# Graph attention layer over sorted edges: a short column and row-by-row stores of the first block's fix rows, on SyncE and ScalarE

## Chip, cores and metric

The kernel runs on one core of a Trainium2 chip. The time is the device time of one execution in microseconds (us); before the change it is 729.79 us, the median of three runs (729.54 to 730.4). Traces come from one profiled execution.

## What is computed

The reference is one layer of a graph network over 100,000 nodes of 32 features and 25,000 edges, sorted by their destination `dst`:

```python
h = jnp.maximum(_layernorm(x, axis=-1), 0.0)
x = x + gnn(h, edge_attr, src, dst)

# gnn(feat, r_feat, ...):
feat_src = (feat @ W2s + b2s).reshape(n, H, F)        # H = 2 heads, F = 32
feat_dst = (feat @ W2d + b2d).reshape(n, H, F)
en, ev = feat_src[src], feat_dst[dst]
e = jnp.sum(leaky_relu(en + ev, 0.2) * attn, axis=-1, keepdims=True)
alpha = softmax of e over the edges with the same dst
msg = jax.nn.softmax(en * r_feat * alpha, axis=-1)
g_sum = jnp.sum(jax.ops.segment_sum(msg, dst, num_segments=n), axis=1)
rst = (feat + g_sum) @ W1 + b1
```

So every node gets `x + relu(ln(x)) @ W1 + b1`, and a node with incoming edges gets the sum of its edges' messages through W1 as well.

## The kernel before, in words

**Node part.** The 100,000 nodes lie on 125 partitions, and are handled in 13 chunks (M), twelve of 4 units and a last one of 2. A chunk is loaded (`move`, line 490), normalized on VectorE and ScalarE (lines 1155 to 1166), transposed and multiplied on TensorE, added to x by VectorE (`node_adds`, line 1174) and stored by ScalarE's queue (`node_store`, line 492). MBEFORE = 2 chunks come ahead of the loop over edge groups, and one chunk goes with each of the next groups.

**Edge part.** Edge e lies on one of 128 partitions. C = 196 columns are two blocks: block 0 has 64 columns (8192 edges, 64 on a partition), block 1 has 132, and its last partition is padded. For a column, GpSimd (POOL) gathers one row of x for each partition by an indirect DMA, for `src` and for `dst` (`gather`, line 568). The columns are worked off in 13 groups (GROUPS: eleven of 16, one of 12, one of 8), each of which waits for its gathers (line 1199). SINGLE = 8: the `src` rows of the last 8 columns are not gathered by POOL but row by row by SyncE, 1024 DMAs of 128 bytes, each with its address read from `single_idx` in loads of 32 values (lines 534 to 539).

**Results of the edges.** Since edges are sorted, the edges of a node are a run, and the last edge of a run holds its sum. Groups of 8 or 12 columns (GROUPS3, 8 in block 0 and 11 in block 1, `third`) give the finished rows in `base`, in units of up to 8 columns (line 1375 counts `s_row` up). Rows are stored over those of the node part, so every such store comes after all node stores. POOL stores a column by one indirect DMA (`store_rows`, line 634); rows that aren't the last of a run go to NOWHERE and are skipped. SyncE stores the first 6 columns row by row (STORED, lines 545 to 553, 768 DMAs), ScalarE the next 3 (ASTORED, `rows_stored`, lines 784 to 791, 384 DMAs, in pieces between its activations). SyncE's part begins when all node stores are done:

```python
            sp.wait_ge(s_row, 1)
            sp.wait_ge(s_row_idx, 16)
            for b in range(XB):
                sp.wait_ge(s_store[b], 32 * len(range(b, M, XB)))
```

The last of these is line 545. The addresses come from `store_idx`, which ScalarE loads (line 828) behind the last node chunk, since it lies over a buffer of the node part.

**Fix rows.** A run that began on an earlier partition and ends on this one needs the sums of the partitions before it. `fix(k)` works out these rows, at most one for a partition and block, and POOL stores them with one indirect DMA a block: block 0's ahead of its first store of block 1, block 1's as its last DMA (`store_fix`). Engines don't wait for each other at the end otherwise; each waits for its own DMAs to land.

The order of work on each engine is the order of the code. POOL does all its 384 gathers, then waits for the node stores, then does 187 + 2 stores. SyncE does its bulk loads, its gathers, its stores. Nothing on POOL or SyncE waits during the gathers but for indices.

Of the kernel before, what the change touches and what calls it, by code (L numbers as in the profile page):

```python
# [5 lines left out]
def gnn_kernel(nc, x, src, dst, edge_attr, W1, b1, W2s, b2s, W2d, b2d, attn, out):  # L6
    fp32, bf16, i32 = mybir.dt.float32, mybir.dt.bfloat16, mybir.dt.int32
    ALU, ACT, AX = mybir.AluOpType, mybir.ActivationFunctionType, mybir.AxisListType
    ds = bass.ds
# [11 lines left out]

    EP = 128
# [7 lines left out]
    LASTROW = E - EDGE0[1] - (EP - 1) * CB  # L30
    PADS = CB - LASTROW
# [3 lines left out]
    SINGLE = 8  # L35
# [10 lines left out]
    assert C % G == 0 and CA % G == 0 and 0 < LASTROW <= CB and EARLY <= G  # L46
# [64 lines left out]
    MBEFORE = 2  # L111
# [10 lines left out]
    r_e = edge_attr.rearrange("e h f -> e (h f)")  # L122

    ctx = ExitStack()
    with ctx:
# [45 lines left out]

        single_idx = sb("single_idx", [1, EP * SINGLE], i32)

        src_far = sb("src_far", [EP, SINGLE], i32)
        scat_far = sb("scat_far", [EP, POOL0], i32)
# [30 lines left out]
        store_idx = sqm[0:1].rearrange("p n f -> p (n f)")[:, 0:EP * POOL0].bitcast(i32)  # L206
# [107 lines left out]
        src_single = nc.dram_tensor("src_single", [EP * SINGLE, 1], i32, kind="Internal").ap()  # L314
        scat_rows = nc.dram_tensor("scat_rows", [EP * POOL0, 1], i32, kind="Internal").ap()
# [20 lines left out]
        s_far = sem("s_far")  # L336
        s_scat_far = sem("s_scat_far")
# [88 lines left out]
        s_fixscat = sem("s_fixscat")  # L426
        s_single_scat = sem("s_single_scat")
# [17 lines left out]
        s_fixed = sem("s_fixed")  # L445
# [6 lines left out]
        def rows_full(k):  # L452
            return ((0, EP, CA),) if k == 0 else ((0, EA, CB), (EA, EP - 1, CB), (EP - 1, EP, LASTROW))

        def gathered(g):
            c0, n = GROUPS[g]
            early = EARLY if g == 0 else 0
            single = SINGLE if g == NG - 1 else 0
            return 16 * (2 * (n - early) - single)

        IDX_DMAS = (1, 3 + (PADS > 0))

        def load_indices(engine, k, tile, of, done):
            c0 = COL0[k]
            for p0, p1, n in rows_full(k):
                e0 = EDGE0[k] + p0 * COLS[k]
                engine.dma_start(tile[p0:p1, c0:c0 + n],
                                 of[e0:e0 + (p1 - p0 - 1) * COLS[k] + n].rearrange("(p c) -> p c", c=n)).then_inc(done[k], 16)
            if k == 1 and PADS:
                engine.dma_start(tile[EP - 1:EP, C - PADS:C], of[0:PADS].rearrange("(p c) -> p c", p=1)).then_inc(done[k], 16)  # L470

        EXT_DMAS = 6
# [20 lines left out]

        block = ctx.enter_context(nc.Block(no_gpsimd_drain=True))

        @block.sync
        def _(sp):
            load_indices(sp, 0, dst_idx, dst, s_dst)

            sp.wait_ge(s_pads, 1)  # L500
            one_row = lambda a, b: dst[a:b].rearrange("(p c) -> p c", p=1)
            sp.dma_start(dst_ext[0:1, 1:CA + 2], one_row(0, CA + 1)).then_inc(s_ext, 16)
            for k, p0, p1 in ((0, 1, EA + 1), (0, EA + 1, EP), (1, 0, EA), (1, EA, EP - 1)):
                n = COLS[k]
                sp.dma_start(dst_ext[p0:p1, EXT0[k]:EXT0[k] + n + 2],
                             bass.AP(tensor=dst.tensor, offset=dst.offset + EDGE0[k] + p0 * n - 1, ap=[[n, p1 - p0], [1, n + 2]])
                             ).then_inc(s_ext, 16)
            sp.dma_start(dst_ext[EP - 1:EP, EXT0[1]:EXT0[1] + LASTROW + 1], one_row(E - LASTROW - 1, E)).then_inc(s_ext, 16)
# [3 lines left out]
            def load_attr(k):  # L512
                for p0, p1, n in rows_full(k):
                    e0 = EDGE0[k] + p0 * COLS[k]
                    sp.dma_start(er[p0:p1, COL0[k]:COL0[k] + n, :],
                                 r_e[e0:e0 + (p1 - p0 - 1) * COLS[k] + n, :].rearrange("(p c) j -> p c j", c=n)
                                 ).then_inc(s_attr[k], 16)
                if k == 1 and PADS:
                    sp.dma_start(er[EP - 1:EP, C - PADS:C, :], r_e[0:PADS, :].rearrange("(p c) j -> p c j", p=1)
                                 ).then_inc(s_attr[1], 16)  # L520
# [4 lines left out]
            load_indices(sp, 1, dst_idx, dst, s_dst)  # L525
            load_attr(0)
            for m in range(1, XB):
                move(sp, m, True)
            load_attr(1)

            sp.wait_ge(s_single_idx, 32)
            for e0 in range(0, EP * SINGLE, AT_ONCE):
                e1 = min(e0 + AT_ONCE, EP * SINGLE)
                _, nodes = nc.values_load_multi_w_load_instructions(
                    single_idx[0:1, e0:e1], engines=[mybir.EngineType.SP], min_val=0, max_val=(N - 1) * ROW_BYTES,
                    skip_runtime_bounds_check_because="src has nodes of x")
# [18 lines left out]
            sp.wait_ge(s_single_scat, 16 * EP * STORED)  # L555

        @block.gpsimd
        def _(pool):
# [22 lines left out]
            with pool.If(flag != 0):  # L581
# [3 lines left out]
                for k in (0, 1):  # L585
                    nc.gpsimd.iota(iota_i[:, block_cols(k)], pattern=[[1, COLS[k]]], base=EDGE0[k], channel_multiplier=COLS[k]
                                   ).then_inc(s_iota, 1)
                nc.gpsimd.iota(iota_o, pattern=[[1, PIECE]], base=0, channel_multiplier=0).then_inc(s_iota, 1)
# [12 lines left out]
                for k in (0, 1):  # L601
                    rows_of = lambda v: v[EDGE0[k]:EDGE0[k] + EP * COLS[k], :].rearrange("(p c) w -> p (c w)", p=EP)
                    nc.gpsimd.dma_start(src_idx[:, block_cols(k)], rows_of(src_sorted)).then_inc(s_reload, 16)
                    nc.gpsimd.dma_start(flat(er[:, block_cols(k), :]), rows_of(attr_sorted)).then_inc(s_reload, 16)
                one = lambda a, b: dst_sorted[a:b, :].rearrange("(p c) w -> p (c w)", p=1)
                nc.gpsimd.dma_start(dst_ext[0:1, 1:CA + 2], one(0, CA + 1)).then_inc(s_reload, 16)
                for k, p0 in ((0, 1), (1, 0)):
                    n = COLS[k]
                    nc.gpsimd.dma_start(dst_ext[p0:p0 + EP - 1, EXT0[k]:EXT0[k] + n + 2],
                                        bass.AP(tensor=dst_sorted.tensor, offset=dst_sorted.offset + EDGE0[k] + p0 * n - 1,  # L610
                                                ap=[[n, EP - 1], [1, n + 2]])).then_inc(s_reload, 16)
                nc.gpsimd.dma_start(dst_ext[EP - 1:EP, EXT0[1]:EXT0[1] + CB + 1], one(EP * C - CB - 1, EP * C)).then_inc(s_reload, 16)
# [24 lines left out]
            def store_fix(k):  # L637

                pool.wait_ge(s_fixs, k + 1)
                store_rows(fix_idx[:, k:k + 1], fix_rows[k][:], s_fixscat)  # L640
# [12 lines left out]
            store_fix(1)  # L653
# [3 lines left out]
            pool.wait_ge(s_fixscat, 32)  # L657

        @block.scalar
        def _(act):  # L660
            load_indices(act, 0, src_idx, src, s_src)
            load_indices(act, 1, src_idx, src, s_src)
# [12 lines left out]
            act.wait_ge(s_far, 1)  # L675
            act.dma_start(src_single.rearrange("(p c) w -> p (c w)", c=SINGLE), src_far[:]).then_inc(s_single_idx, 16)
            act.wait_ge(s_single_idx, 16)
            act.dma_start(single_idx[0:1, 0:EP * SINGLE], src_single.rearrange("(a p) w -> a (p w)", a=1)).then_inc(s_single_idx, 16)
# [92 lines left out]
            act.wait_ge(s_scat_far, 1)  # L771
            for c, n in ((0, STORED), (STORED, ASTORED)):
                act.dma_start(scat_rows[EP * c:EP * (c + n), :].rearrange("(p c) w -> p (c w)", c=n), scat_far[:, c:c + n]
                              ).then_inc(s_scat_dram, 16)

# [19 lines left out]
            for g, (c0, n) in enumerate(GROUPS):  # L795
# [29 lines left out]
                if m == M - 1:  # L825

                    act.wait_ge(s_scat_dram, 32)
# [16 lines left out]
            for _ in stored:  # L844
                pass
            act.wait_ge(s_act_scat, 16 * EP * ASTORED)
# [154 lines left out]
        def _(dve):  # L1001
# [3 lines left out]
            V.memset(dst_ext[96:EP, EXT0[1] + LASTROW:C + 4], NOWHERE).then_inc(s_pads, 1)  # L1005
# [24 lines left out]
            with dve.If(flag != 0):  # L1030
                for k in (0, 1):
                    dve.wait_ge(s_attr[k], 16 * IDX_DMAS[k])
                dve.wait_ge(s_border, 16)
                dve.wait_ge(s_iota, 3)
# [8 lines left out]
                        lambda: V.tensor_scalar(smaller, own_dst, float(N), None, ALU.is_ge),  # L1043
                        lambda: V.scalar_tensor_tensor(place, own_no, -float(E), smaller, ALU.add, ALU.mult))
# [25 lines left out]
                dve.wait_ge(s_reload, 16 * 9)  # L1070
# [13 lines left out]
            V.tensor_scalar(src_far[:], src_idx[:, SINGLE0:C], float(ROW_BYTES), None, ALU.mult).then_inc(s_far, 1)  # L1084
# [5 lines left out]
            real, keep, moved = reset[:], reset_head[:], reset_tail[:]  # L1090
# [404 lines left out]
```

## Time and profile before

| | |
|---|---|
| median of three runs | 729.79 us |
| the profiled execution | 730.42 us |
| its span in the trace | 728.8 us |
| POOL (GpSimd) busy | 549.7 us, 579 instructions |
| VectorE busy | 494.7 us, 790 instructions |
| TensorE matmuls / ScalarE busy | 309.8 / 182.6 us |
| DMA traffic | 42.20 MB, mean 58 GB/s |
| chain that ended last | POOL 48%, issue 20%, VectorE 10% |

The queues of SyncE and ScalarE that issue DMAs (SPq, ACTq in the rows) are not counted as busy. The idle time of a group stands behind the name of what released it; "issue" is time in which the engine waited for nothing that the profile shows.

### The profile page before, as it was taken

Reading aid. Unit: us, or ns where it says so; the run is one execution under the profiler, and the core shown is the slowest. Engines: PE = TensorE matmul, PEld = TensorE weight load, DVE = VectorE, ACT = ScalarE, POOL = GpSimd, SP = SyncE. Lnnn points to the kernel's source line nnn. Section 1 sums busy time; section 2 is a strip of 40 time slices with the busy share of each in tenths; the row PEclk is TensorE's granted clock in tenths of the full one; section 3 lists DMA queues with packets and bytes.
Section 4 is the critical chain, followed back from the end, with each engine's and each line's share of the span. In section 5 each row is a group of like instructions: output and inputs, shape, how many; then the busy total and the mean of one; then the engine's idle time right before and its main releaser. Section 6 shows DMA issues by size and latency. Waiting matters only on the chain.

```text
span 728.8 us, 10319 instructions
## 1 busy us (share of the span) xinstructions
PE 309.8 (43%) x1873; PEld 250.4 (34%) x1873; DVE 494.7 (68%) x790; ACT 182.6 (25%) x278; POOL 549.7 (75%) x579
## 2 busy tenths in 40 slices
PE   0055559562546447370837473765112211112820
PEld 0055347451344336260635353543011100112710
DVE  6844998848868486847787785764876666766540
ACT  2112332212134142423333332432112111131110
POOL 6777777777777777777777777777777777777776
PEclk9996787795768858695768777876655555555555
DMA  5983440432041322222040301110000000000000
GB/s 142 277 162 79 120 126 15 126 72 70 13 106 36 70 71 71 70 70 72 14 128 13 98 15 35 50 41 8 9 10 10 13 14 13 13 12 13 15 13 11
DMA packets 28117, 42.20 MB, mean 58 GB/s; under 512 B 15246, under 2 KB 24542, under 8 KB 24794
## 3 DMA queue, kind: packets, MB, share of 16 engines
q10 hardware_dynamic: 5351, 22.80, 10.5%
q0 software_dynamic: 18336, 8.85, 7.7%
q1 hardware_dynamic: 4364, 9.89, 5.6%
q14 instruction: 51, 0.42, 0.2%
q8 instruction: 15, 0.25, 0.1%
HBM read 26.08 MB, written 16.05 MB: 58 GB/s over the span
## 4 chain that ended last, share of the span: by engine, by line
POOL 48%; issue 20%; DVE 10%; PE 8%; ACTq 8%; ACT 4%; DMA 1%; POOLq 0%; DVEq 0%
POOL ends L568 46%; ACTq L791 7%; PE ps_b L929 2%; POOL out_dram L634 2%; PE ps_en L994 2%; PE ps_te L922 1%; ACT ends L762 1%; PE ps_s L964 1%; ACT ut L768 1%; ACTq L784 1%; DVE ends L1334 1%; DVE fwd L1456 1%; DVE er L1448 1%; DVE er L1324 1%; DVE ps_few L1322 0%
## 5 line engine op out<-in xcount | busy, mean ns | idle before, releaser
L568 POOL DMA_INDIRECT ends<-in_x_dram,dst_idx x196 | 186.3, 951 | 59.8 <-issue 59.8
L634 POOL DMA_INDIRECT out_dram<-ends,scat_idx x187 | 182.8, 977 | 57.1 <-issue 56.5
L568 POOL DMA_INDIRECT ends<-in_x_dram,src_idx x188 | 177.9, 946 | 59.2 <-issue 57.0
L897 PE MATMUL ps_te<-ident,xce 128*128 128x128 f32 x98 | 27.5, 435 | 158.6 <-DVE xce L1209 141.8
L876 PE MATMUL ps_om<-w_blocks,htm 128*125 128x128 f32 x400 | 76.3, 318 | 0.0
L897 PEld LDWEIGHTS ps_te<-ident,xce 128*128 128x128 f32 x98 | 17.5, 217 | 165.8 <-DVE xce L1209 144.2
L922 PE MATMUL ps_te<-ident,ends 128*128 128x128 f32 x49 | 15.7, 394 | 131.6 <-ACT ends L762 126.7
L1174 DVE TENSOR_TENSOR xm<-ps_om,xm 125x512 f32<-125x512 f32 x50 | 33.4, 686 | 51.7 <-PE ps_om L876 51.7
L876 PEld LDWEIGHTS ps_om<-w_blocks,htm 128*125 128x125 f32 x400 | 65.1, 205 | 0.0
L863 PE MATMUL ps_tm<-ident,xcm 125*128 125x125 f32 x200 | 35.4, 306 | 46.9 <-DVE xcm L1166 35.9
L922 PEld LDWEIGHTS ps_te<-ident,ends 128*128 128x128 f32 x49 | 7.3, 189 | 135.7 <-ACT ends L762 129.3
L703 ACT ACTIVATE htm<-ps_tm 128x500 f32<-128x500 f32 x50 | 29.4, 588 | 74.5 <-PE ps_tm L863 74.5
L875 PE MATMUL ps_om<-bias_parts,ones 128*125 128x128 bf16 x200 | 46.2, 231 | 0.0
L863 PEld LDWEIGHTS ps_tm<-ident,xcm 125*128 125x128 f32 x200 | 26.3, 159 | 51.1 <-issue 23.5
L964 PE MATMUL ps_s<-w2s_blocks,hte 128*128 128x256 f32 x98 | 39.4, 494 | 0.0
L964 PE MATMUL ps_s<-w2d_blocks,hte 128*128 128x256 f32 x98 | 38.9, 488 | 0.0
L1375 DVE TENSOR_TENSOR ends<-ps_b,ends 128x256 f32<-128x256 f32 (+1 forms) x30 | 11.2, 374 | 39.8 <-PE ps_b L929 39.8
L719 ACT ACTIVATE small_s<-ps_s 128x512 f32<-128x512 f32 (+1 forms) x25 | 14.7, 589 | 89.9 <-PE ps_s L964 89.9
L1199 DVE TENSOR_REDUCE ps_few<-ends 128x32 f32<-128x1024 f32 (+2 forms) x13 | 15.1, 1160 | 30.8 <-DMA ends<-in_x_dram,dst_idx 30.8
L690 ACT ACTIVATE sqm<-xcm 125x2048 f32<-125x2048 f32 (+1 forms) x13 | 24.0, 1845 | 42.0 <-DVE xcm L1158 42.0
L1161 DVE TENSOR_REDUCE varm<-sqm 125x64 f32<-125x2048 f32 (+1 forms) x13 | 28.6, 2203 | 8.5 <-ACT sqm L690 8.5
L929 PE MATMUL ps_b<-w_blocks,ut 128*128 128x128 f32 x98 | 27.5, 414 | 13.3 <-ACT ut L768 13.3
(204 smaller groups left out, 828.5 us busy)
## 6 DMA issues: line engine op xcount, KB each, us to landing
ends<-in_x_dram SPq DMA_DIRECT2D x1024, 0.1 KB
out_dram<-ends SPq DMA_DIRECT2D x768, 0.1 KB
out_dram<-xm ACTq DMA_DIRECT2D x12, 896.0 KB
xm<-in_x_dram ACTq DMA_DIRECT2D x9, 896.0 KB
out_dram<-ends ACTq DMA_DIRECT2D x384, 0.1 KB
er<-in_edge_attr_2x_dram SPq DMA_DIRECT2D x1, 3696.0 KB
ends<-in_x_dram,dst_idx POOLq DMA_INDIRECT x196, 2.4
ends<-in_x_dram,src_idx POOLq DMA_INDIRECT x188, 2.4
```

Of the source, the lines that this page charges most:

```text
L568: nc.gpsimd.indirect_dma_start(ends[:, side, j, :], None, x, bass.IndirectOffsetOnAxis(ap=idx[:, j:j + 1], axis=0)).then_inc(done, 16)
L634: nc.gpsimd.indirect_dma_start(out, bass.IndirectOffsetOnAxis(ap=idx, axis=0), of, None, bounds_check=largest, oob_is_err=False).then_inc( ...
L703: nc.scalar.activation(htm[u % 2][:], ps_tm[:, 0:4 * PN], ACT.Relu).then_inc(s_htm, 1)
L791: act.dma_start(out_bytes[ds(v, ROW_BYTES)], base[p:p + 1, j, :].bitcast(u8), bounds_check="skip_entire_dma").then_inc(s_act_scat, 16)
L863: t = nc.tensor.transpose(ps_tm[:, g * PN:(g + 1) * PN], flat(xcm[:, a:a + G, :]), ident[0:PN, 0:PN])
L875: nc.tensor.matmul(o, ones[:, 0:PN], biased("b1"), start=True, stop=False)
L876: mm = nc.tensor.matmul(o, htm[u % 2][:, g * PN:(g + 1) * PN], w1_blocks[:], start=False, stop=True)
L897: t = nc.tensor.transpose(ps_te[:, o * EP:(o + 1) * EP], flat(xce[:, side, c + a * G:c + (a + 1) * G, :]), ident[0:EP, 0:EP])
L922: mm = nc.tensor.transpose(ps_te[:, a * EP:(a + 1) * EP], flat(run_t[k][u % 2][:, c + a * G:c + (a + 1) * G, :]), ident[0:EP, 0:EP])
L929: mm = nc.tensor.matmul(ps_b[0:EP, a * G * F:(a + 1) * G * F], ut[:, a * EP:(a + 1) * EP], w1_blocks[:], start=True, stop=True)
L964: mm = nc.tensor.matmul(o, rows_t[a], w[:], start=False, stop=f == len(factors) - 1)
L1174: V.tensor_tensor(o, ps_om[u % 2][0:PN, :], o, ALU.add).then_inc(s_done, 1)
```

## The change

- **Short column.** Block 1 has 16,808 edges = 40 x 132 + 88 x 131. Before, partitions 0 to 126 had 132 and the last was short. Now partitions 0 to 39 (SHORT = 40) have 132 edges and the others 131, and column 64 (SHORT_COL) holds edges on 40 partitions only. POOL neither gathers nor stores it: SyncE gathers its 2 x 40 rows ahead of its other gathers and stores its 40 rows behind its other stores. Partitions without an edge in it are handled by small masks (`short_real`, `short_low`, `short_pad`).
- SINGLE goes from 8 to 7, so SyncE gathers 128 x 7 rows for `src`, and POOL one column more.
- MBEFORE goes from 2 to 3.
- **Fix rows of block 0.** SyncE stores rows 0 to 79 row by row as the last it does, ScalarE rows 80 to 127 behind its other stores; rows without a closing run are skipped by address. POOL stores the fix rows of block 1 only.
- Two more small DMAs by ScalarE bring the addresses into `store_idx`, one more those of the short gathers. The mask of padded edges (`real`) and two products go.
- The branch for unsorted edges, which isn't run with these inputs, is changed to match.

```diff
+    SHORT = E - EP * (C - 1)
+    SHORT_COL = CA
-    SINGLE = 8
+    SINGLE = 7
+    FIX_SP = 80
-    MBEFORE = 2
+    MBEFORE = 3
...
+        def store_fixed(engine, kind, p0, p1):
+            at = EP * POOL0 + SHORT
+            for e0 in range(p0, p1, 32):
+                e1 = min(e0 + 32, p1)
+                _, nodes = nc.values_load_multi_w_load_instructions(
+                    store_idx[:, at + e0:at + e1], engines=[kind], min_val=0, max_val=(N - 1) * ROW_BYTES,
+                    skip_runtime_bounds_check_because="a DMA to NOWHERE is skipped")
+                for p, v in enumerate(nodes, e0):
+                    engine.dma_start(out_bytes[ds(v, ROW_BYTES)], fix_rows[0][p:p + 1, :].bitcast(u8), bounds_check="skip_entire_dma"
+                                     ).then_inc(s_fixsingle, 16)
...
         def _(sp):
...
-            sp.wait_ge(s_single_idx, 32)
+            sp.wait_ge(s_single_idx, 48)
+            for e0 in range(0, 2 * SHORT, AT_ONCE):
...
+                for e, v in enumerate(nodes, e0):
+                    p, side = e // 2, e % 2
+                    sp.dma_start(ends[p:p + 1, side, SHORT_COL, :].bitcast(u8), x_bytes[ds(v, ROW_BYTES)]).then_inc(s_short, 16)
...
-            sp.wait_ge(s_single_scat, 16 * EP * STORED)
+            sp.wait_ge(s_row, FIRST3[T0[1]] + 1)
+            for e0 in range(0, SHORT, STORED_AT_ONCE):
...
+                for p, v in enumerate(nodes, e0):
+                    sp.dma_start(out_bytes[ds(v, ROW_BYTES)], base[p:p + 1, SHORT_COL, :].bitcast(u8), bounds_check="skip_entire_dma"
+                                 ).then_inc(s_single_scat, 16)
+            sp.wait_ge(s_fixs, 1)
+            store_fixed(sp, mybir.EngineType.SP, 0, FIX_SP)
+            sp.wait_ge(s_single_scat, 16 * (EP * STORED + SHORT))
+            sp.wait_ge(s_fixsingle, 16 * EP)
...
         def _(pool):
...
-                    if side == 0 and j >= SINGLE0:
+                    if j == SHORT_COL or side == 0 and j >= SINGLE0:
                         continue
...
-                if t == T0[1]:
-                    store_fix(0)
...
+                        if j == SHORT_COL:
+                            continue
                         store_rows(scat_idx[:, j:j + 1], base[:, j, :], s_scat[t])
                         scattered[t] += 1
-            store_fix(1)
+            pool.wait_ge(s_fixs, 2)
+            store_rows(fix_idx[:, 1:2], fix_rows[1][:], s_fixscat)
...
         def _(act):
...
             for _ in stored:
                 pass
+            act.wait_ge(s_fixs, 1)
+            store_fixed(act, mybir.EngineType.Activation, FIX_SP, EP)
             act.wait_ge(s_act_scat, 16 * EP * ASTORED)
...
         def _(dve):
...
+            V.memset(ends[:, :, SHORT_COL, :], 0.0).then_inc(s_far, 1)
+            V.tensor_scalar(src_far[:, 2:2 + SINGLE], src_idx[:, SINGLE0:C], float(ROW_BYTES), None, ALU.mult).then_inc(s_far, 1)
+            V.tensor_scalar(src_far[:, 0:1], src_idx[:, SHORT_COL:SHORT_COL + 1], float(ROW_BYTES), None, ALU.mult).then_inc(s_far, 1)
+            V.tensor_scalar(src_far[:, 1:2], dst_ext[:, EXT0[1] + 1:EXT0[1] + 2], float(ROW_BYTES), None, ALU.mult).then_inc(s_far, 1)
...
+                if g == GA:
+                    dve.wait_ge(s_short, 16 * 2 * SHORT)
...
+                    low = score[:, :, SHORT_COL]
+                    step(V.scalar_tensor_tensor(low, low, short_real[:, 0:1], short_low[:], ALU.mult, ALU.add))
...
+                    step(V.tensor_scalar(fix_base[:, k, :], base[:, SHORT_COL + 1, :], short_pad[:, 0:1], None, ALU.mult))
+                    V.scalar_tensor_tensor(fix_base[:, k, :], base[:, SHORT_COL, :], short_real[:, 0:1], fix_base[:, k, :],
+                                           ALU.mult, ALU.add).then_inc(s_softmax, 1)
```

## Rows read from the trace of the kernel before

**Rows 1.** The page: each engine's busy time, share and instructions

```profile
PE 309.8 (43%) x1873; PEld 250.4 (34%) x1873; DVE 494.7 (68%) x790; ACT 182.6 (25%) x278; POOL 549.7 (75%) x579
```

**Rows 2.** The page's costliest groups, those of POOL

```profile
L568 POOL DMA_INDIRECT ends<-in_x_dram,dst_idx x196 | 186.3, 951 | 59.8 <-issue 59.8
L634 POOL DMA_INDIRECT out_dram<-ends,scat_idx x187 | 182.8, 977 | 57.1 <-issue 56.5
L568 POOL DMA_INDIRECT ends<-in_x_dram,src_idx x188 | 177.9, 946 | 59.2 <-issue 57.0
```

**Rows 3.** POOL's timeline: first gather, three stores; then its stores' landing times

```profile
3.78 1.12 POOL L568 DMA_INDIRECT ends<-in_x_dram,src_idx  x1 [2.17 <-DMA src_idx<-in_src_dram]
...
556.25 0.97 POOL L634 DMA_INDIRECT out_dram<-fix_rows,fix_idx  x1 [0.30 <-issue]
...
710.86 0.97 POOL L634 DMA_INDIRECT out_dram<-ends,scat_idx  x1 [0.30 <-issue]
...
726.20 0.97 POOL L634 DMA_INDIRECT out_dram<-fix_rows,fix_idx  x1 [0.30 <-issue]
...
DMA to landing us min/median/max: 2.1/2.1/3.2
```

**Rows 4.** Timeline of SyncE's queue: all of its single-row DMAs

```profile
18.42 450.50 SPq L539 DMA_DIRECT2D ends<-in_x_dram  x1024
482.51 241.80 SPq L553 DMA_DIRECT2D out_dram<-ends  x768
```

**Rows 5.** Waits of SyncE's queue: us in total, times, longest

```profile
SPq L545 <- DMA out_dram<-xm: 11.3, 1, 11.3
...
SPq L125 <- DMA out_dram<-ends: 0.7, 1, 0.7
```

**Rows 6.** SyncE's instructions by line, ns min/median/max, first and last start

```profile
L539 SPq DMA_DIRECT2D ends<-in_x_dram x1024: 227/228/4524, 18.4 to 468.7; - x171
L534 SPq TENSOR_LOAD <-single_idx x32: 2119/2125/4172, 16.1 to 454.9; - x32
L553 SPq DMA_DIRECT2D out_dram<-ends x768: 73/222/279, 482.5 to 724.2; - x192
L548 SPq TENSOR_LOAD <-sqm x24: 1866/2034/2151, 480.4 to 712.3; - x24
```

**Rows 7.** SyncE in short windows: a free block, a stalled stretch, a skipped block

```profile
89.23 10.36 SPq L539 DMA_DIRECT2D ends<-in_x_dram  x31
...
58.34 12.63 SPq L539 DMA_DIRECT2D ends<-in_x_dram  x28
...
490.23 5.24 SPq L553 DMA_DIRECT2D out_dram<-ends  x32
```

**Rows 8.** Timelines of VectorE (groups 9 and 10) and ScalarE, last node chunk

```profile
405.82 1.23 DVE L1199 TENSOR_REDUCE ps_few<-ends 128x32 f32<-128x1024 f32 x1 [0.72 <-DMA ends<-in_x_dram,dst_idx]
446.24 1.23 DVE L1199 TENSOR_REDUCE ps_few<-ends 128x32 f32<-128x1024 f32 x1 [4.88 <-DMA ends<-in_x_dram,dst_idx]
...
473.63 0.23 ACTq L828 DMA_DIRECT2D sqm<-scat_rows  x1
476.97 0.78 ACTq L492 DMA_DIRECT2D out_dram<-xm  x2
```

**Rows 9.** VectorE: starts of groups 0 and 1, and its waits for gathers

```profile
70.48 1.22 DVE L1199 TENSOR_REDUCE ps_few<-ends 128x32 f32<-128x1024 f32 x1
97.93 1.22 DVE L1199 TENSOR_REDUCE ps_few<-ends 128x32 f32<-128x1024 f32 x1
...
DVE ps_few L1199 <- DMA ends<-in_x_dram,dst_idx: 30.8, 5, 10.8
```

**Rows 10.** Timeline of VectorE: the last but one unit of rows

```profile
704.01 0.42 DVE L1375 TENSOR_TENSOR ends<-ps_b,ends 128x256 f32<-128x256 f32 x1 [2.94 <-PE ps_b L929]
```

**Rows 11.** ScalarE: its single-row stores by line, and its last activation

```profile
L791 ACTq DMA_DIRECT2D out_dram<-ends x384: 90/218/530, 511.1 to 700.4; - x192
...
704.23 0.28 ACT L768 ACTIVATE ut<-ps_te 128x128 f32<-128x128 f32 x1 [1.52 <-PE ps_te L922]
```

More of the change, by code:

```diff
@@ L45, in gnn_kernel, with rows_of_block, second @@
     POOL0 = STORED + ASTORED
-    assert C % G == 0 and CA % G == 0 and 0 < LASTROW <= CB and EARLY <= G
+    FIX_SP = 80
+    assert C % G == 0 and CA % G == 0 and 0 < SHORT < EP and EARLY <= G
+    def rows_of_block(k):
+        if k == 0:
+            return ((0, EP, 0, CA),)
+        def second(p0, p1):
+            if p1 <= SHORT:
+                return p0, p1, EDGE0[1] + p0 * CB, CB
+            return p0, p1, EDGE0[1] + SHORT + p0 * (CB - 1) - 1, CB - 1
+        return tuple(second(*p) for p in ((0, 32), (32, SHORT), (SHORT, SHORT + 80), (SHORT + 80, EP)))
     def block_cols(k):
@@ L170, in gnn_kernel @@
         scat_idx = sb("scat_idx", [EP, C], i32)
[L172 to L175 removed]
+        single_idx = sb("single_idx", [1, 2 * SHORT + EP * SINGLE], i32)
+        src_far = sb("src_far", [EP, 2 + SINGLE], i32)
+        scat_far = sb("scat_far", [EP, POOL0 + 1], i32)
+        fix_far = sb("fix_far", [EP, 1], i32)
+        short_real = sb("short_real", [EP, 1])
+        short_pad = sb("short_pad", [EP, 1])
+        short_low = sb("short_low", [EP, H])
+        short_no = sb("short_no", [EP, 1])
         fix_f = sb("fix_f", [EP, 2])
@@ L458, in gathered, with load_attr, load_ext, part @@
             single = SINGLE if g == NG - 1 else 0
-            return 16 * (2 * (n - early) - single)
-        IDX_DMAS = (1, 3 + (PADS > 0))
+            short = 2 if g == GA else 0
+            return 16 * (2 * (n - early) - single - short)
+        IDX_DMAS = (1, 4)
         def load_indices(engine, k, tile, of, done):
[L464 to L472, printed above, removed]
+            for p0, p1, e0, step in rows_of_block(k):
+                engine.dma_start(tile[p0:p1, block_cols(k)],
+                                 bass.AP(tensor=of.tensor, offset=of.offset + e0, ap=[[step, p1 - p0], [1, COLS[k]]])
+                                 ).then_inc(done, 16)
+        def load_attr(engine, k, of, done):
+            for p0, p1, e0, step in rows_of_block(k):
+                engine.dma_start(flat(er[p0:p1, block_cols(k), :]),
+                                 bass.AP(tensor=of.tensor, offset=of.offset + e0 * HF,
+                                         ap=[[step * HF, p1 - p0], [1, COLS[k] * HF]])).then_inc(done, 16)
+        EXT_DMAS = 8
+        def load_ext(engine, of, done):
+            def part(p0, p1, c, n, e, step):
+                engine.dma_start(dst_ext[p0:p1, c:c + n],
+                                 bass.AP(tensor=of.tensor, offset=of.offset + e, ap=[[step, p1 - p0], [1, n]])).then_inc(done, 16)
+            part(0, 1, 1, CA + 1, 0, CA)
+            part(1, EA + 1, 0, CA + 2, CA - 1, CA)
+            part(EA + 1, EP, 0, CA + 2, (EA + 1) * CA - 1, CA)
+            c = EXT0[1]
+            part(0, SHORT, c, CB + 2, EDGE0[1] - 1, CB)
+            first = EDGE0[1] + SHORT * CB
+            part(SHORT, SHORT + 80, c + 2, CB, first, CB - 1)
+            part(SHORT + 80, EP - 1, c + 2, CB, first + 80 * (CB - 1), CB - 1)
+            part(EP - 1, EP, c + 2, CB - 1, E - CB + 1, CB - 1)
+            part(SHORT, EP, c, 2, first - 1, CB - 1)
         def here_of(v, k):
@@ L497, in _ @@
         def _(sp):
-            load_indices(sp, 0, dst_idx, dst, s_dst)
+            load_indices(sp, 0, dst_idx, dst, s_dst[0])
             sp.wait_ge(s_pads, 1)
[L501 to L507, printed above, removed]
@@ L508, in _ @@
-            sp.dma_start(dst_ext[EP - 1:EP, EXT0[1]:EXT0[1] + LASTROW + 1], one_row(E - LASTROW - 1, E)).then_inc(s_ext, 16)
+            load_ext(sp, dst, s_ext)
             sp.dma_start(border[:], dst[EDGE0[1] - 1:EDGE0[1]].rearrange("(a c) -> a c", a=1).to_broadcast([EP, 1])
                          ).then_inc(s_border, 16)
[L512 to L520, printed above, removed]
@@ L554, in _ @@
                                  ).then_inc(s_single_scat, 16)
-            sp.wait_ge(s_single_scat, 16 * EP * STORED)
+            sp.wait_ge(s_row, FIRST3[T0[1]] + 1)
+            for e0 in range(0, SHORT, STORED_AT_ONCE):
+                e1 = min(e0 + STORED_AT_ONCE, SHORT)
+                _, nodes = nc.values_load_multi_w_load_instructions(
+                    store_idx[:, EP * POOL0 + e0:EP * POOL0 + e1], engines=[mybir.EngineType.SP], min_val=0,
+                    max_val=(N - 1) * ROW_BYTES, skip_runtime_bounds_check_because="a DMA to NOWHERE is skipped")
+                for p, v in enumerate(nodes, e0):
[5 more added lines that the diff above has]
+            sp.wait_ge(s_fixsingle, 16 * EP)
         @block.gpsimd
@@ L601, in _ @@
                 for k in (0, 1):
[L602 to L612, printed above, removed]
+                    load_indices(nc.gpsimd, k, src_idx, src_sorted, s_reload)
+                    load_attr(nc.gpsimd, k, attr_sorted, s_reload)
+                load_ext(nc.gpsimd, dst_sorted, s_reload)
                 nc.gpsimd.dma_start(border[:], bass.AP(tensor=dst_sorted.tensor, offset=dst_sorted.offset + EDGE0[1] - 1,
@@ L1004, in _ @@
             V.memset(dst_ext[0:1, 0:1], NOWHERE)
-            V.memset(dst_ext[96:EP, EXT0[1] + LASTROW:C + 4], NOWHERE).then_inc(s_pads, 1)
+            V.memset(dst_ext[96:EP, C + 3:C + 4], NOWHERE).then_inc(s_pads, 1)
+            V.memset(short_real[:], 0.0).then_inc(s_short_set, 1)
+            V.memset(short_pad[:], 1.0).then_inc(s_short_set, 1)
+            V.memset(short_low[:], -BIG).then_inc(s_short_set, 1)
+            dve.wait_ge(s_short_set, 3)
+            V.memset(short_real[0:SHORT, :], 1.0).then_inc(s_short_set, 1)
+            V.memset(short_pad[0:SHORT, :], 0.0).then_inc(s_short_set, 1)
+            V.memset(short_low[0:SHORT, :], 0.0).then_inc(s_short_set, 1)
+            dve.wait_ge(s_short_set, 6)
             V.memset(xce_flat[:, 0:NB + G * HF], 0.0).then_inc(s_clear, 1)
@@ L1069, in _ @@
                     dve.wait_ge(s_colscat, 48 * c + 48)
-                dve.wait_ge(s_reload, 16 * 9)
+                dve.wait_ge(s_reload, 16 * (2 * sum(IDX_DMAS) + EXT_DMAS + 1))
                 for k in (0, 1):
```

87 lines of the change are left out of this document (48 added, 39 removed).

## The prediction

> **What bounds the kernel now.** The page comes first. GpSimd (POOL) is busy for 75% of the span, VectorE for 68% [rows 1]. By that share alone POOL has 180 us to spare. Its groups and its order of time say otherwise [rows 2, 3]. The idle time ahead of its 196 + 188 gathers and 187 stores is "issue", a pause of 0.30 us between two DMAs; only 0.6 of the 57.1 us ahead of the stores was ended by anything else. Busy and idle time together make a step of 237.1/188 = 1.26 us for a gather and 239.9/187 = 1.28 us for a store, and 246.1 + 237.1 + 239.9 = 723.1 us in all. With two stores of fix rows that is the whole time from the first gather at 3.78 us to the last store, which ends at 727.17 us. So POOL bounds the kernel, end to end.
>
> There is a second queue that fills the span nearly as well, and the page's busy table doesn't have it: SyncE (SPq) [rows 4]. It issues 1024 single-row gathers from 18.42 to 468.92 us, stands 11.3 us at line 545 until the last node store has landed [rows 5], loads addresses and issues 768 single-row stores from 482.51 to 724.31 us. Its last landing takes 0.7 us more [rows 5], so it is done at 725.0, 3.8 us before the span's end. The last store of POOL starts at 726.20 and the span ends at 728.8. **Two queues end within 4 us of each other**, so what the change does is the later of the two new ends.
>
> The profiled execution took 730.42 us, its span 728.8: 1.6 us lie around the span. It stands 0.63 us above the median of 729.79. I make the sum on the span.
>
> **POOL: what it loses.** The short column 64 takes two gathers away, SINGLE = 7 gives one back: 383 instead of 384, -1.25 us. Of the stores, column 64 and the fix rows of block 0 (the one at 556.25 [rows 3]) go: -2 x 1.28 = -2.56 us. Together **-3.8 us**, if rows come in time. They do: the last but one unit of rows is ready at 704.43 and POOL takes it at 710.86 [rows 3, 10]. With POOL 3.8 us earlier 2.6 us are left even if VectorE doesn't move, and it moves too, for its last groups wait for the same gathers. The dozen small VectorE instructions that are added at the start lie beside 11 us in which nothing of POOL depends on them; the three in the softmax and the fix cost some 0.2 us each, inside that margin. By POOL alone the span would be 725.0.
>
> **SyncE's gathers.** 2 x 40 short + 128 x 7 = 976 instead of 1024. Inside a block without a stall, 31 of them take 10.36 us, so 30 steps of (10.36 - 0.23)/30 = 0.34, of which 0.228 is the DMA, 0.029 a register move and the rest pauses [rows 6, 7]. Some steps of that block have longer pauses; I take 0.322 (0.34 would take 0.8 us more off). Each block of 32 has a load of addresses of 2.13 us ahead; there are 31 instead of 32. So 48 x 0.322 + 2.16 = 17.6 us less. All of 1024 would take 1024 x 0.322 + 31 x 2.16 = 397 us and took 450.5, so 54 us are stalls: as the 28 DMAs that take 12.6 us from 58 us on [rows 7]. The same bytes are loaded and stored, so I keep the stalls; the last node store, half a chunk, now falls into this stretch as well, and I put nothing for it. The start is set by SyncE's own 14 bulk issues and the first address load (2.2 us before 18.42); two more issues for dst_ext lie ahead of its wait for the weights, and would cost 0.8 us if that didn't cover them. End of the gathers: 468.9 - 17.6 = **451.3**.
>
> **The 11.3 us wait goes.** MBEFORE = 3 handles the last node chunk with edge group 9 in place of 10. Today group 10 starts at 446.24, when its gathers land; ScalarE issues the addresses of line 828 at 473.63 and the last node store at 476.97 [rows 8]. Group 9 starts at 405.82 today, also released by its gathers, now 2.5 us earlier at most; with the half chunk in it the store goes out 30.7 us later, near 435, and lands 3.4 us after (476.97 to 480.36, from the end of the wait). That is 12 us ahead of 451.3. One chunk more comes ahead of the edge loop. The first two groups start 27.5 us apart (70.48, 97.93 [rows 9]), while POOL brings a group's gathers in 32 x 1.26 = 40 us, so some 25 us are made good within the first groups; five of the 13 waited for gathers, 30.8 us in all [rows 9].
>
> **SyncE's stores.** They begin after one address load of 2.03 us: 451.4 + 2.1 = 453.6 in place of 482.5, **29.0 us earlier**. A skipped store (row goes to NOWHERE) costs a step of (5.24 - 0.07)/31 = 0.167, as in the second block, all skipped [rows 7]; the median store, executed, has 0.222 against 0.073 for the DMA itself [rows 6], so a step of 0.32. In the reference's inputs 389 of these 768 rows are last of their run and not a row's closing run; 389 x 0.325 + 379 x 0.176 + 23 x 2.13 = 242 against 241.8 in the trace, so the model holds (0.176 is 0.167 with the longer pauses that some steps have). Of the new ones:
> - short column: 40 rows, 30 executed: 9.75 + 1.76 + 2 address loads of 2.13 = 15.8 us.
> - fix rows 0 to 79: 38 of 80 have a closing run: 12.35 + 7.4 + 3 x 2.13 = 26.1 us. Bounds: all skipped 20, all executed 32.4 us.
>
> Rows and addresses for both are long there (the fix rows of block 0 before 500 us). Last store: 724.3 - 29.0 + 15.8 + 26.1 = 737.2. Its landing, 1.2 us from its start (0.2 + 0.7 and a pause, longer here because the last one today is a skipped row), and the 0.4 us between the last landing and the end of the span today (POOL's last DMA starts at 726.20 and lands 2.1 later [rows 3]) make a span of **738.8 us**: 10.0 us more than now, 13.8 more than POOL needs. SyncE is the new bound.
>
> **ScalarE** has its last activation at 704.23 and all 384 stores out by 700.6 [rows 11]. 48 fix rows, 13 executed: 13 x 0.31 + 35 x 0.19 + 2 loads of 2.1 = 15 us, ends near 720 and is covered by SyncE and POOL. The median store of ScalarE has the same 0.22 us as SyncE's.
>
> **Rule against rule.** The row says that one store of 128 fix rows on POOL costs 1.28 us [rows 3], and SyncE pays 26 us for 80 of the same rows. The Trainium skill (Perfetto Trace Analysis, DMA Optimizations) says that small DMAs have much overhead per transfer and are better batched. That is this trade, and the trace agrees, with 0.01 us a row against 0.32. The same section says that where descriptor generation is the limit, spreading DMAs over sync, scalar and GpSimd may help; by that the time would be the one of the first rival.
>
> **Rivals.**
> - *POOL stays the bound.* The move takes from the fuller queue. Time: 730.4 - 3.8 = 726.6 for the profiled run, 726.0 as a median. For it: POOL is the saturated queue. Against: SyncE has 3.8 us of slack and 29 from its earlier start, 33 in all, and gets 42 + a landing. It decides at SyncE's store start of 440 or earlier, for which 11 of the 54 us of stalls in the gathers must vanish. This is the rival on the other side.
> - *The wait stays.* If the node pipeline runs late (the chunk ahead isn't caught up), line 545 ends after 451.3, and each us later is one more. At 460, 748; if it stays at 480.4, 242 + 42 us after it come to 767. For it: eight of the 13 groups today did not wait for their gathers, so VectorE runs late at those. Against: 12 us of margin.
> - *The chain of the last rows* (ScalarE, TensorE, VectorE) ends later and holds POOL. Price: what it slips over 2.6 us; the new bound covers 13 us of that, so the time stays 740.
>
> **Numbers.** SyncE as the bound, with the start at 451: 83 in 100; the first rival 7; the second 8 (mostly near 748); the third 2. Forecast: span 738.8 + 1.6 - 0.6 = 739.8. Its own bounds: stalls of the gathers one tenth off (5 us), fix rows' price within their bounds by some 2, which gives 735 to 746; I widen the upper end to 748, where most of the second rival begins. Left out are the first rival, the far part of the second and a few misses of the forecast's own, 2 in 10. Against 729.79, 0.2% is 1.5 us, about what a measurement of this kernel can tell: faster 0.07, same 0.03, slower 0.90.
>
> **What would show it.** POOL has 383 + 187 indirect DMAs, without gaps, and ends near 723.4, 14 us before the span's end. SyncE's gathers end near 451, line 545's wait is gone, its stores of base start near 453.6, the short ones near 697, the fix rows near 712 and end near 737. ScalarE ends near 720. The chain that ended last is SyncE's issue, no longer POOL's. It is wrong if SyncE is done before 726, if its gathers end later or earlier than 451 by over 5 us, or if a wait stays at line 545.

## The result, and the profile after

The changed kernel takes 743.15 us (median of three runs: 743.42, 743.15, 737.04) against 729.79 before: ratio 1.0154, interval 1.0108 to 1.0199. It is slower, as forecast (739.8, range 735 to 748). The profiled execution took 743.42 us, its span 741.7.

From the page of the changed kernel: each engine's busy time, then the chain of waits and POOL's stores.

```profile
PE 307.6 (41%) x1873; PEld 249.4 (34%) x1873; DVE 494.5 (67%) x799; ACT 182.7 (25%) x278; POOL 546.2 (74%) x576
...
POOL 50%; issue 20%; DVE 8%; ACTq 8%; PE 7%; ACT 4%; DMA 1%; POOLq 0%; DVEq 0%
...
L683 POOL DMA_INDIRECT out_dram<-ends,scat_idx x186 | 181.6, 976 | 56.7 <-issue 56.1
```

No engine is busier than before by more than 0.1 us; POOL has three DMAs and 3.5 us less [rows 1, 2]. The chain still names POOL for half of the span and SyncE for nothing. A reader who trusts it looks in the wrong place: SyncE's queue doesn't appear in it, neither here nor before. The time is found in the queue's own timeline (start, us).

```profile
26.73 45.42 SPq L575 DMA_DIRECT2D ends<-in_x_dram  x80
74.41 381.75 SPq L583 DMA_DIRECT2D ends<-in_x_dram  x896
458.49 241.99 SPq L597 DMA_DIRECT2D out_dram<-ends  x768
702.65 12.09 SPq L606 DMA_DIRECT2D out_dram<-ends  x40
716.94 23.39 SPq L543 DMA_DIRECT2D out_dram<-fix_rows  x80
```

The 768 stores take the time that they took before (241.80, [rows 4]) and begin 24 us earlier, and 40 + 80 single-row stores stand behind them. SyncE issues its last at 740.1; the span ends at 741.7. POOL and ScalarE have finished long before (POOL's last DMA; then ScalarE's queue, with its last node store, which now goes out before SyncE's gathers end, and its last stores):

```profile
721.76 0.97 POOL L683 DMA_INDIRECT out_dram<-fix_rows,fix_idx  x1 [0.30 <-issue]
```

```profile
434.18 0.78 ACTq L532 DMA_DIRECT2D out_dram<-xm  x2
...
702.08 12.36 ACTq L543 DMA_DIRECT2D out_dram<-fix_rows  x48
```

POOL ends 4.4 us earlier than at 726.20 + 0.97 [rows 3] and gains nothing by it. The waits of SyncE's queue (us in total, times, longest) show that the wait of 11.3 us for the last node store [rows 5] is gone, and that there is a new one at its first gathers:

```profile
SPq L570 <- DMA single_idx<-src_single: 7.2, 1, 7.2
```

### The profile page after: what moved, and what is told of

Its sections match the earlier page's. It is cut to its first block, busy times and chain, and to the rows that moved or that the text cites. A ratio compares the mean times of both kernels' runs of the same rounds, so it can differ in the third digit from the quotient of the medians.

```text
span 741.7 us, 10577 instructions
## 1 busy us (share of the span) xinstructions
PE 307.6 (41%) x1873; PEld 249.4 (34%) x1873; DVE 494.5 (67%) x799; ACT 182.7 (25%) x278; POOL 546.2 (74%) x576
## 4 chain that ended last, share of the span: by engine, by line
POOL 50%; issue 20%; DVE 8%; ACTq 8%; PE 7%; ACT 4%; DMA 1%; POOLq 0%; DVEq 0%
POOL ends L624 48%; ACTq L841 7%; PE ps_b L981 2%; POOL out_dram L683 2%; PE ps_en L1046 2%; PE ps_te L974 1%; ACT ends L810 1%; ACT ut L816 1%; ACTq L834 1%; PE ps_s L1016 1%; DVE ends L1410 1%; DVE fwd L1537 1%; DVE er L1529 1%; DVE er L1400 1%; DVE ps_few L1398 0%
## 5 line engine op out<-in xcount | busy, mean ns | idle before, releaser
L915 PEld LDWEIGHTS ps_tm<-ident,xcm 125*128 125x128 f32 x200 | 26.7, 162 | 64.2 <-DVE xcm L1231 26.1
L803 ACT ACTIVATE ends<-ends 128x768 f32<-128x768 f32 (+1 forms) x19 | 14.3, 753 | 70.5 <-DVE ends L1410 54.1
```

The costliest lines, as they stand in the source:

```text
L915: t = nc.tensor.transpose(ps_tm[:, g * PN:(g + 1) * PN], flat(xcm[:, a:a + G, :]), ident[0:PN, 0:PN])
```

## The experiments

Two theories stood at the start. One: SyncE's queue of single-row DMAs is the bound, and the 25 us of its fix rows are what the time is made of. The other: the third node chunk ahead, the short column or the late start of the gathers cost the time. Later the question was why SyncE's gathers end 5 us after the forecast. Ratios are to the kernel before, run on the same chip.

**fix_by_pool.** The fix rows of block 0 go back to POOL (all 128, ScalarE's 48 too), and the waits for them go with them; everything else of the change stays.

```diff
             for t, (c0, n) in enumerate(GROUPS3):
+                if t == T0[1]:
+                    pool.wait_ge(s_fixs, 1)
+                    store_rows(fix_idx[:, 0:1], fix_rows[0][:], s_fixscat)
...
-            store_fixed(sp, mybir.EngineType.SP, 0, FIX_SP)
...
-            store_fixed(act, mybir.EngineType.Activation, FIX_SP, EP)
```

> The changed kernel with the fix rows of block 0 stored by GpSimd (POOL) again, one indirect DMA ahead of its first store of block 1. Theory (SyncE's queue of single-row DMAs is the bound, by 13 us over POOL): SyncE is done with the short column near 715, POOL's stream of DMAs ends at 722.8 + 1.28 = 724.1, span 725.7, time 727.3, that is 2.5 us under the kernel before and 16 under the changed one. Rival (the third node chunk ahead or the short column cost the time, through VectorE or the late start of the gathers): the time stays above 738.

727.43 us (726.98 to 728.02), ratio 0.9965 (0.9952 to 0.9979): 0.1 us from the expectation, 16 us under the changed kernel, and **faster than both kernels**, if by 0.35% only against the kernel before. POOL is the last again, and SyncE is done at 713 (timelines of POOL and of SyncE's queue):

```profile
723.29 0.97 POOL L680 DMA_INDIRECT out_dram<-fix_rows,fix_idx  x1 [0.30 <-issue]
```

```profile
701.07 12.01 SPq L606 DMA_DIRECT2D out_dram<-ends  x40
```

**no_sp_fix.** The same question with the work left out: rows 0 to 79 of block 0's fix rows are stored by nobody.

```diff
             sp.wait_ge(s_fixs, 1)
-            store_fixed(sp, mybir.EngineType.SP, 0, FIX_SP)
             sp.wait_ge(s_single_scat, 16 * (EP * STORED + SHORT))
-            sp.wait_ge(s_fixsingle, 16 * EP)
+            sp.wait_ge(s_fixsingle, 16 * (EP - FIX_SP))
```

> The changed kernel without the 80 fix rows of SyncE: the fix rows 0 to 79 of block 0 are left out and nobody stores them. Theory: the 25 us come off SyncE, which is done near 716, and POOL is the bound again, ending at 722.8: span 724.4, time 726.0, which is the time that the rival of the prediction gave to a POOL-bound kernel. Rival (something else than these rows ends late): above 735.

726.47 us (725.99 to 727.25), ratio 0.9953 (0.9938 to 0.9968). That is the time of a kernel bound by POOL, which the prediction had put at 726.0. The 80 rows are worth 16.7 us of time: all that SyncE stands out over POOL.

**fix_sp_32.** Another split: 32 rows for SyncE, 96 for ScalarE.

```diff
-    FIX_SP = 80
+    FIX_SP = 32
```

> The changed kernel with the fix rows split 32 to SyncE and 96 to ScalarE in place of 80 and 48. Theory (each queue pays per row: 0.325 us executed and 0.176 skipped on SyncE, 0.31 and 0.185 on ScalarE, 2.1 us for each load of 32 addresses): SyncE loses 48 rows, 16 of them executed, and two loads: 15.1 us, its end goes to 725.2. ScalarE gets 13.0 us more, its last issue goes from 714.4 to 727.5 and becomes the last of the three queues: span 729, time 730 to 731. Rival (both queues share one limit, so that a row costs the same wherever it is): span within 3 us of 741.7.

732.54 us (731.6 to 733.21), ratio 1.0039 (1.0024 to 1.0055). 11 us under the changed kernel, so the rival is out: rows moved to the other queue do shorten the span. It is 1.5 to 2.5 us over the expected 730 to 731. The timelines of SyncE's and of ScalarE's queue:

```profile
716.33 9.01 SPq L543 DMA_DIRECT2D out_dram<-fix_rows  x32
```

```profile
702.85 26.53 ACTq L543 DMA_DIRECT2D out_dram<-fix_rows  x96
```

SyncE is done at 725.3, as expected (725.2). ScalarE begins 0.8 us later than in the changed kernel and pays 14.2 us for 48 rows more, not 13.0; it ends at 729.4 and is now the last of the three. A row costs about the same on either queue: 23.39 us for 80 rows on SyncE in the changed kernel, 26.53 us for 96 on ScalarE here, address loads between them included.

**two_ahead.** The changed kernel with MBEFORE = 2.

> The changed kernel with two node chunks ahead of the edge loop as before, nothing else undone. Theory: the last node store lands near 480 again, SyncE waits for it, its stores start at 482.5 in place of 458.5, and all 24 us come out at the end: time 767. Rival (SyncE doesn't set the end): within 3 us of the changed kernel's 743, or under it.

765.91 us (763.13 to 767.68), ratio 1.0487. The wait is back, twice as long, because the gathers end earlier than before and the node store does not (waits and timeline of SyncE's queue):

```profile
SPq L589 <- DMA out_dram<-xm: 21.2, 1, 21.2
```

```profile
481.77 241.81 SPq L597 DMA_DIRECT2D out_dram<-ends  x768
...
739.95 23.35 SPq L543 DMA_DIRECT2D out_dram<-fix_rows  x80
```

The stores start 23.3 us later and the last row ends 23.0 us later. The third chunk ahead doesn't cost the time; it hides 23 us of it.

**before_three_ahead.** The same step alone, in the kernel before.

```diff
-    MBEFORE = 2
+    MBEFORE = 3
```

> The kernel before with three node chunks ahead in place of two, nothing else. Theory: SyncE's gathers end near 469 as before, the wait at its stores of 11.3 us is gone, its stores run from about 471.5 to 713, 11 us earlier, and POOL still ends at 727.2: time within 1 us of the kernel before. Rival (the wait of SyncE mattered to the end): 1 to 4 us faster. Second rival (a third chunk ahead costs time of its own through VectorE's later start): slower by over 1.5 us.

730.49 us (ten runs, 729.02 to 730.72), ratio 1.0002 (0.9992 to 1.0011): no difference. SyncE's stores start at 471.63, 10.9 us earlier, but POOL's last DMA starts at 725.53 and ends the kernel (SyncE's queue, then POOL):

```profile
471.63 242.26 SPq L553 DMA_DIRECT2D out_dram<-ends  x768
```

```profile
725.53 0.97 POOL L634 DMA_INDIRECT out_dram<-fix_rows,fix_idx  x1 [0.30 <-issue]
```

The chunk ahead is worth nothing under one bound and 23 us under the other.

**before_fix_rows.** The fix rows alone, in the kernel before: their addresses behind those of the other row stores, `store_fixed` on SyncE for 80 rows and on ScalarE for 48, POOL's DMA gone. The edits are those of the change.

> The kernel before with only the fix rows of block 0 changed: rows 0 to 79 by SyncE, 80 to 127 by ScalarE, no short column, two chunks ahead, SINGLE = 8. Theory: SyncE's base stores end at 724.3 as before, the 80 fix rows and their three address loads add 25.5 us behind them, landing and end 1.4 us: span 751.5, time 753, and POOL ends 1.3 us earlier for nothing. Rival (these rows find room beside POOL's stream): within 2 us of the kernel before.

753.8 us (751.21 to 753.99), ratio 1.0315 (1.0295 to 1.0335), as expected. The timeline of SyncE's queue:

```profile
483.32 242.19 SPq L567 DMA_DIRECT2D out_dram<-ends  x768
727.74 22.95 SPq L505 DMA_DIRECT2D out_dram<-fix_rows  x80
```

The price of the move stands alone here: 25 us on a queue that had 3.8 us to spare.

**fix_pool_two_ahead.** The short column and SINGLE = 7 alone: `fix_by_pool` with MBEFORE = 2.

> The kernel before with the short column and SINGLE = 7 alone: fix rows by GpSimd, two node chunks ahead. Theory: SyncE's stores start near 482, its 40 rows of the short column end at 482 + 242 + 2 + 12 = 738, span 739.5, time 741, and what the short column takes off POOL (2.5 us) brings nothing without the third chunk ahead. Rival (POOL is the bound as soon as the fix rows are its own): 727 to 728.

739.74 us (738.36 to 740.76), ratio 1.0133 (1.0111 to 1.0155). The short rows end at 736.9 (SyncE's queue), 1 us before the expected 738:

```profile
724.90 12.01 SPq L606 DMA_DIRECT2D out_dram<-ends  x40
```

So the short column alone makes the kernel slower, the chunk alone does nothing, and both together, with the fix rows left to POOL, are the fastest kernel of this study that stores every row.

**bulk_after_idx.** From here on the question is the gathers' end at 456.2 in place of 451.3. Here SyncE's bulk loads wait until ScalarE's writes of addresses have landed.

```diff
             sp.wait_ge(s_w, WEIGHT_DMAS)
+            sp.wait_ge(s_single_idx, 32)
             move(sp, 0, True)
```

> The changed kernel with SyncE's bulk loads held until ScalarE's two writes of row addresses have landed (a wait for 32 on their semaphore ahead of the first bulk load). Theory (the small writes of addresses stand behind the bulk loads, which makes SyncE's gathers start 5 to 8 us late): the writes land within 3 us of their issue, the gathers start near 21.5, and SyncE, the bound, ends up to 3 us earlier than in the changed kernel run beside it. Rival (the stalls of the gathers under the bulk loads take up whatever the start gains): the gathers start earlier and their end and the time stay within 1 us.

740.36 us (737.52 to 742.61), ratio 1.0137 (1.0105 to 1.0169). The gathers start at 21.5 and end at 453.6 (in the profiles of the changed kernel: 26.7 and 23.0, both with the end at 456.2 to 456.4). The time is 3.0 us under the changed kernel's beside it, but the intervals overlap: the sign fits, the size isn't settled. Nor does the theory's way fit. The second write of addresses, issued at 9.81, landed 3.5 us later with the bulk loads held back, as against 3.6 beside them (after_again), and the first gather of the third block of 32, the 65th, goes out at 65.3 as in the changed kernel: what the start gained was gone by then, and the earlier end came later on.

**after_again.** The changed kernel, unedited.

> The changed kernel once more, to stand beside the others on one chip. Its three runs lay at 743.4, 743.2 and 737.0. Theory (the spread comes from how long the writes of addresses take to land among the bulk loads): a profile with the gathers' start near 23 in place of 26.7 has its end earlier by some 2 us, 740 to 742 in all. Rival (a chip-to-chip or clock effect): the profile shows the same start of the gathers and another length of the same stores.

743.31 us (739.9 to 743.65), ratio 1.0167 (1.0142 to 1.0192). The profile has its gathers' start at 23.02 but their end at 456.43, later than the other profile by 0.3, and the span is 741.9 against 741.7. So the first theory of the expectation falls: a start 3.7 us earlier brought nothing at the end. The rival falls too: the 768 stores take 241.96 us against 241.99. How much the end of the gathers varies by itself is seen in the runs that leave them as they are in the changed kernel: it lies at 454.4 (fix_by_pool), 455.4 (no_sp_fix), 455.7 (fix_sp_32), 456.2 and 456.4. The scatter of single runs (737 to 744) isn't explained.

**before_idx_late.** The kernel before, with the addresses later.

```diff
             dve.wait_ge(s_src[1], 16 * IDX_DMAS[1])
-            V.tensor_scalar(src_far[:], src_idx[:, SINGLE0:C], float(ROW_BYTES), None, ALU.mult).then_inc(s_far, 1)
...
                 step(V.tensor_tensor(cnext[:, b], here[k], following[k], ALU.is_equal))
+            V.tensor_scalar(src_far[:], src_idx[:, SINGLE0:C], float(ROW_BYTES), None, ALU.mult).then_inc(s_far, 1)
```

> The kernel before with the addresses of SyncE's gathers worked out 2.5 us later by VectorE (behind the comparisons of neighbouring edges), nothing else. Theory (addresses that come after the first bulk loads are issued wait for them, and delay the gathers by more than they are late themselves; the stalls under the bulk loads take part of it back): the gathers start near 23 in place of 18.4 and end 1 to 5 us later than 468.9; the time stays near 730, since the stores wait for the node store at 480 anyway. Rival (the late start in the changed kernel comes from its longer list of bulk issues alone): the gathers start within 1 us of 18.4.

One run: 729.65 us. The timeline of ScalarE's queue, which writes the addresses out and reads them back, and of SyncE's:

```profile
10.55 0.38 ACTq L676 DMA_DIRECT2D src_single<-src_far  x1
17.08 0.24 ACTq L678 DMA_DIRECT2D single_idx<-src_single  x1
```

```profile
24.40 445.01 SPq L539 DMA_DIRECT2D ends<-in_x_dram  x1024
```

The write is issued 2.6 us later than before (10.55 against 7.96), behind SyncE's first bulk load at 10.29, and takes 6.5 us to land in place of 2.5; the gathers start 6.0 us later. Their end is later by only 0.5 us (469.4 against 468.9): by the 64th gather it has caught up (56.0 against 55.9), in the stretch of the bulk loads. In this kernel a late start explains a wait at the first gathers, as at line 570 of the changed one, and not a late end.

**old_attr_shape.** The changed kernel, the attributes of block 1 loaded in the old parts.

```diff
         def load_attr(engine, k, of, done):
+            if k == 1 and done is not s_reload:
+                for p0, p1, n in ((0, 112, CB), (112, 127, CB), (127, 128, 44)):
...
```

> The changed kernel with the edge attributes of block 1 loaded as the kernel before loads them, in parts of 112, 15 and 1 partitions and the pads, in place of 32, 8, 80 and 8. Partitions from 41 on get the attributes of other edges, so part of the result is computed from wrong data; all the work is the same. Theory (the new shape of this bulk load holds up SyncE's gathers between the 32nd and the 64th by 5 to 7 us, whatever their start and however many chunks are ahead): the 64th gather goes out near 59 in place of 65.5, the gathers end near 451, the time is about 738 against the 743.2 and 743.3 of the changed kernel. Rival (the third node chunk or the late addresses hold them up): the 64th gather stays at 65 to 66, the end at 456, the time within 1.5 us of 743.

740.63 us (740.33 to 741.11), ratio 1.0145 (1.0128 to 1.0161). The 65th gather (behind 64, where the expectation counts the 64th) goes out at 63.3 (65.3 in the changed kernel, expected 59). The gathers end at 453.6:

```profile
72.03 381.55 SPq L591 DMA_DIRECT2D ends<-in_x_dram  x896
```

That is 2.6 us before the changed kernel's end, half of what was expected, and only 0.8 before the earliest end with the new parts untouched, 454.4. bulk_after_idx reaches the same 453.6 with the new parts. The time is 2.5 us lower, but the interval overlaps the one of after_again (1.0142 to 1.0192). The effect has the expected sign; one profile doesn't settle its size.

**before_new_attr_shape.** The kernel before with the new parts.

```diff
             def load_attr(k):
+                if k == 1:
+                    for p0, p1 in ((0, 32), (32, 40), (40, 120), (120, 128)):
...
```

> The kernel before with the edge attributes of block 1 loaded in the parts of the changed kernel: 32, 8, 80 and 8 partitions, of which those from 40 on start one edge earlier each. These partitions get the attributes of other edges, so part of the result is computed from wrong data; all the work is the same. Theory (the shape of the load is what holds SyncE's gathers up): the gathers start at 18.5 as before, the 64th goes out near 65 in place of 58.4, and they end 5 us later, near 474; the time stays near 730, since SyncE's stores wait for the node store at 480. Rival: the 64th gather stays below 61 and the end below 470.

One run: 730.24 us. SyncE's queue in a window of its timeline, 45 to 66 us, first the kernel before, then this one:

```profile
45.77 20.37 SPq L539 DMA_DIRECT2D ends<-in_x_dram  x46
```

```profile
45.47 20.58 SPq L546 DMA_DIRECT2D ends<-in_x_dram  x38
```

Eight gathers fewer in the same 20 us, the 65th at 64.2 in place of 58.3: the parts of the load do hold the gathers up there. But they end at 470.4, 1.5 us late in place of the expected 5, and 1.0 later than in three other runs of the kernel before (469.3 to 469.4): later stalls were shorter.

## Why the prediction was right, and where a step was off

**Right: the bound changes from POOL to SyncE.** The prediction took the later of two queue ends, and the experiments show both. With the fix rows on SyncE left out or given back the time is 726.5 and 727.4, with them 743. The first rival (POOL stays the bound, 726.0) had the right price for a state that the changed kernel isn't in; no_sp_fix is in it.

**Right: POOL's loss.** Three DMAs, -3.8 us forecast; its last DMA ends at 722.73 in place of 727.17, -4.4. Rows came in time: "issue" ended all but 0.6 us of its idle time ahead of the stores.

**Right: the wait goes.** The last node store was put at 435 and is issued at 434.18. The second rival (the wait stays, 767) is what two_ahead shows, 765.9.

**Missed: SyncE's gathers.** "End of the gathers: 468.9 - 17.6 = 451.3" is 4.9 us early. Two things were wrong in it. The start was said to be set by SyncE's own issues, 18.4 as before; it is 23.0 to 26.7, because the addresses are written 1.9 us later and have not been read back when SyncE is done with its bulk issues. That cost little at the end where it was tried alone (before_idx_late, 0.5 us). And "the same bytes are loaded, so I keep the stalls": the bytes are the same, their parts aren't. The old parts in the changed kernel brought the end 2.6 us forward, the new parts in the kernel before put it 1.0 to 1.5 us back, and with nothing changed about the gathers the end varies by 2 us. So the parts are a likely cause of 1 to 3 of the 4.9 us, and the rest stays open. The term that was put at nothing, the last node store among the gathers, isn't the cause: with two chunks ahead, where that store comes after them, they end later (458.3 in two_ahead, 457.5 in fix_pool_two_ahead).

**The other terms.** Base stores 242 forecast, 242.0 measured. Short column 15.8 forecast, 14.3 measured from the end of the base stores (700.48) to its own (714.74); its second address load took 0.78 us. Fix rows 26.1 forecast, 25.6 measured (714.74 to 740.33). The errors add up: +4.9 - 1.5 - 0.5 = +2.9, and the span is 741.7 in place of 738.8. That two small errors took 2 us off the large one is luck. The range held it, and its upper side was what the late end of the gathers needed.

**ScalarE** was put at "near 720" and is done at 714.4: its last activation came 4.4 us earlier (699.85 against 704.23, [rows 11]), since VectorE ran 4.4 us earlier there (its multiplication of 128x4096 values starts at 626.33 against 630.72). It was covered either way.

**Missed: what the profile would show.** "The chain that ended last is SyncE's issue": the page's chain has no SyncE in it. What showed the bound was each queue's own timeline.

**The two rules.** The Trainium skill (Perfetto Trace Analysis, DMA Optimizations) says that small DMAs have a significant overhead for each transfer and are better joined into larger ones. The prediction took this trade for a case of it. But that rule is about the size of a transfer, and here a row is 128 bytes in either form: what the indirect DMA saves is issues. Of these the traces show the price, 23.4 us for 80 rows on SyncE against 1.28 us for 128 rows as one DMA of POOL. The same section of the Trainium skill says that spreading DMAs over the engines that issue them may help where descriptor generation is the limit. In these runs it helped only while the other queue had room: SyncE had 28 us (3.8 and the 24 of its earlier start) and was given 40.

## What to carry to other kernels

- Where several queues fill the span, write down each one's end and its room before moving work between them. The page's busy table doesn't count the queues that issue DMAs, and here its chain left SyncE's out although it set the end; ask for their timelines.
- Moving one indirect DMA of 1.28 us off a full queue cost 0.17 us for each skipped row and 0.32 us for each stored one elsewhere, and 2.0 to 2.1 us for each load of 32 addresses. It did not pay for the 128 fix rows. The short column's move, with 40 rows to store, paid only once the other queue had been given room (here by the node chunk moved ahead).
- A change of three parts can hide that one of them is worth keeping: short column with the chunk ahead, 0.9965; each of them alone, 1.0133 and 1.0002.

## What was unexpected of the hardware

- How long a small write of addresses takes to land varies among bulk loads (measured to the issue of the read-back that waits for it). 4 KB issued at 7.96 us landed 2.5 us later; issued at 10.55, behind the first bulk load, 6.5 us. In the changed kernel 3.5 KB issued 0.2 us ahead of that load took 9.2 us in one profile (10.22 to 19.41) and, issued 0.4 us ahead of it, 3.6 in the other. With the load held back it took 3.5.
- A late start of a queue that stalls anyway cost little: 6.0 us at the start were 0.2 us at the 64th gather and 0.5 us at the end, 450 us later.
- A row DMA that is skipped by its bounds check isn't free: a step of 0.167 us on SyncE against 0.32 for one that moves 128 bytes.
- The same 4.2 MB of attributes, cut into parts of 32, 8, 80 and 8 partitions in place of 112, 15 and 1, let 38 in place of 46 single-row gathers through in 20 us. Why is not shown.
- The changed kernel scatters over 6.6 us (737.0 to 743.7 in seven runs), fix_by_pool over 1.0 (five runs). The queue that bounds them doesn't explain it alone: the kernel before, bound by POOL, covers 728.5 to 731.9 in 42 runs, and old_attr_shape, bound by SyncE, only 740.3 to 741.1 in four. The cause stays open.
